# Keeping stacked K and v of a two-layer Perceiver in SBUF from pass A to pass B

**Trace summary.** The page is one execution under the profiler, slowest core; times in us unless marked ns, Lnnn a source line. Parts: engine busy times, 40 slices in busy tenths (PEclk is TensorE's granted clock), DMA queues, the critical chain, the costliest instruction groups (busy, mean ns, idle before and its releaser), DMA issues. The chain is left out here.

```text
span 382.8 us, 8837 instructions
## 1 busy us (share of the span) xinstructions
PE 315.2 (82%) x3430; PEld 194.6 (51%) x3430; DVE 242.6 (63%) x415; ACT 172.7 (45%) x233; POOL 69.1 (18%) x69
## 2 busy tenths in 40 slices
PE   2698798668976699779997978867598999988996
PEld 1485565116654466535466655521376776643343
DVE  2379889893022111256546999999598999845444
ACT  1735435005866557532321444430097999800220
POOL 2634435800000000040420444440000000000000
PEclk9989989556999869998999999995589999998999
DMA  7787776990899989795009288975039899890000
GB/s 232 178 227 182 206 193 144 278 258 1 190 249 235 227 198 253 277 333 114 2 16 250 66 233 227 239 180 150 1 77 237 206 236 241 324 412 8 2 0 6
DMA packets 29447, 67.83 MB, mean 177 GB/s; under 512 B 3431, under 2 KB 24039, under 8 KB 28904
## 3 DMA queue, kind: packets, MB, share of 16 engines
q1 hardware_dynamic: 29416, 67.41, 65.6%
HBM read 25.49 MB, written 0.03 MB: 67 GB/s over the span
## 5 line engine op out<-in xcount | busy, mean ns | idle before, releaser
L1070 PE MATMUL PS<-kstack,qstack 96*128 96x448 bf16 x224 | 71.2, 412 | 25.7 <-DMA kstack<-kparts 11.8
L1125 PE MATMUL PS<-qstack,kstack 99*128 99x128 bf16 x784 | 65.2, 232 | 10.6 <-DMA kstack<-kparts 7.7
L1100 PE MATMUL PS<-probs,v_c_or_b 128*9 128x64 f32 (+1 forms) x1568 | 65.0, 286 | 7.9 <-DMA v_c_or_b<-w 6.9
L578 ACT ACTIVATE probs<-PS 128x1024 f32<-128x1024 f32 x49 | 49.7, 1024 | 43.9 <-PE PS L1125 34.1
L578 ACT ACTIVATE probs<-kfr 128x1024 f32<-128x1024 f32 x49 | 51.4, 1057 | 29.5 <-DVE kfr L729 23.4
L691 DVE TENSOR_REDUCE row_max<-PS 128x896 f32 (+1 forms) x56 | 57.4, 1083 | 9.7 <-PE PS L1070 9.4
L685 DVE CUSTOM_DVE_ANT_0 masked_out<-PS,mask_c,run_max 128x896 bf16<-128x896 f32 x56 | 60.8, 1146 | 3.9 <-issue 3.3
L1125 PEld LDWEIGHTS PS<-qstack,kstack 99*128 99x128 bf16 x784 | 48.6, 104 | 23.2 <-issue 11.3
L729 DVE TENSOR_TENSOR kfr<-PS,mask_t 128x1024 f32<-128x1024 f32 x49 | 55.9, 1213 | 5.1 <-PE PS L1125 5.1
L1100 PEld LDWEIGHTS PS<-probs,v_c_or_b 128*9 128x9 f32 (+1 forms) x1568 | 37.2, 100 | 29.0 <-ACT probs L578 7.0
L1070 PEld LDWEIGHTS PS<-kstack,qstack 96*128 96x128 bf16 x224 | 15.6, 103 | 59.3 <-DVE run_max L685 25.0
(11 more groups left out here) (179 smaller groups left out, 228.8 us busy)
## 6 DMA issues: line engine op xcount, KB each, us to landing
kstack<-kparts SPq DMA_DIRECT2D x144, 224.0 KB, 4.2
v_c_or_b<-w SPq DMA_DIRECT2D x14, 504.0 KB, 6.3
ctx_c<-ctx_t SPq DMA_DIRECT2D x14, 448.0 KB, 4.7
kparts<-f1w SPq DMA_DIRECT2D x1, 4608.0 KB, 20.4
w<-f0w SPq DMA_DIRECT2D x1, 4096.0 KB, 13.3
kfr<-mask_in SPq DMA_DIRECT2D x14, 224.0 KB, 7.1
w<-f1w SPq DMA_DIRECT2D x1, 2304.0 KB, 10.0
kfr<-mask_cols SPq DMA_DIRECT2D x7, 224.0 KB, 7.7
```

Source lines behind the costliest of these rows:

```text
L578: nc.scalar.activation(probs[:, b, :], src, ACT.Exp, scale=SCALE).then_inc(p_ready, 1)
L1070: ins = nc.tensor.matmul(PS[:, 2 + 2 * (u % 2) + h, 0:HC], qstack[0:NR, u, :, :].rearrange("p a b -> p (a b)"), kstack[0:NR, par, u, h * H ...
L1100: ins = nc.tensor.matmul(PS[32 * j:32 * j + k, 4, oc], weights[:, wc], moving[:, mc], start=False, stop=True, skip_group_check=True)
L1125: ins = nc.tensor.matmul(PS[:, banks.start + h, 128 * (u % 4):128 * (u % 4 + 1)], kstack[0:NS, par, u, k * T:(k + 1) * T], qstack[0:NS, u, ...
```

**Starting point.**

| what | value |
|---|---|
| profiled execution, time / span | 384.96 us / 382.8 us |
| TensorE busy | 315.2 us (82%) |
| VectorE / ScalarE / GpSimd busy | 242.6 / 172.7 / 69.1 us |
| mean granted clock, as a share of full speed | 0.902 |
| first score matmul of pass B, layer 0 | 88.0 us |
| matmuls in the windows from 90 to 160 us | 1130 of the 1176 of that pass B |
| TensorE waiting on `kstack<-kparts`, in pass A / pass B | 11.8 / 7.7 us |
| TensorE waiting on `v_c_or_b1<-w12` | 6.9 us |
| spreading DMAs `kstack<-kparts` | 144, of 224 KB, 4.2 us to land |

**Computes.**

```python
q = (ln(x) @ Wq).reshape(64, 16, 8)          # 16 heads of 8
k = (ctx @ Wk).reshape(6272, 16, 8)
v = (ctx @ Wv).reshape(6272, 16, 8)
s = einsum('lhd,shd->hls', q, k) / sqrt(8)
s = where(mask == 0, -1e9, s)                # layer 1 only
x = x + (softmax(s) @ v) @ Wo + bo
x = x + self_attention(ln(x))
x = x + mixture_of_experts(ln(x))            # 8 experts, top 1, then 16 + 2 shared, top 2
```

**Modification.**

`kstack` gets an area for each of the 7 chunks, and `v_all` gets its own memory. Pass B reads both directly; its 60 spreading DMAs and its 14 copies of v are gone, as are the copies of mask slices. Expert weights lie in the areas of finished chunks, and are loaded during pass B. Parts of K are now kept for two chunks instead of all; ScalarE waits for the spreading of chunk c - 2 before it writes them. The rows of ones in the stack come by DMA instead of a memset. Mask conversion in layer 0 is no longer tied to TensorE's tiles. Chunk loops are written out. `shift` gets 6 and 10 filler matmuls of 512 columns.

```diff
-        kparts = sb("kparts", [128, 3, S], BF16)
-        kstack = sb("kstack", [128, 2, NP, C], BF16)
+        kstack = sb("kstack", [128, NC, NP, C], BF16)
+        late = kstack[:, 4:7, :, :].rearrange("p a b c -> p (a b c)").bitcast(F32)
+        w12 = late[:, 0:W0]
+        kparts = sb("kparts", [128, 3, 2, C], BF16)
-        v_all = w12[:, 0:NT * NV]
+        v_all = sb("v_all", [128, NT * NV])
...
+            def load_ones(first):
+                sp.dma_start(kstack[NR:NS, first:NC, :, :].rearrange("p a b c -> p (a b c)").bitcast(U32),
+                             ones_in[:, first * NP * C // 2:]).then_inc(ones_sem, 16)
...
                     sp.wait_ge(k1_ready, split)
-                        sp.wait_ge(a_ps, scored)
-                    restack(at, par, (0,))
-                        load_mask(at, par)
+                    restack(c, (0,))
                     sp.wait_ge(k2_ready, split)
-                    restack(at, par, (1,))
+                    restack(c, (1,))
...
-                def chunk_b(c, par, half):
-                    sp.wait_ge(s_ps, tiles)
-                    restack(at, par)
-                    if l == 0:
-                        load_raw(at, at_t, par)
-                    sp.wait_ge(pv_done, tiles)
-                    load_v(at_v, par)
-                over_later_chunks(sp, chunk_b)
                 if l == 0:
-                    sp.dma_start(w12[:, :], f0w12).then_inc(w0_sem, 16)
+                    for c in range(2, NC):
+                        sp.wait_ge(mask_ready, c - 1)
+                        load_raw(c)
+                        if c == 4:
+                            sp.wait_ge(s_ps, 3 * CT)
+                            sp.dma_start(w12, f0w12).then_inc(w0_sem, 16)
+                            sp.dma_start(late[:, W0:W0 + E0 // 2 * H0], b1_in).then_inc(b1_sem, 16)
...
+                    if h == 0:
+                        if c >= 2:
+                            act.wait_ge(ks_in[c - 2], STACKED * (l + 1))
-                    nc.scalar.activation(kparts[:, 0, bass.ds(c * C + a, b - a)], kf[:, par, a:b],
+                    nc.scalar.activation(kparts[:, 0, par, a:b], kf[:, par, a:b],
...
             def shift(l):
                 pe.wait_ge(v_ready, 2 * NC * (l + 1))
+                stay_busy(6, 6)
                 pe.wait_ge(mpart_ready, l + 1)
                 nc.tensor.matmul(PS[0:3 * NP, 7, 0:2 * L], mpart[:, :, :].rearrange("p k u -> p (k u)"), identb[:, :],
                                  start=True, stop=True).then_inc(shift_ps, 1)
+                stay_busy(10, 4)
...
+                def values(t):
+                    at = (area(t // CT) * CT + t % CT) * NV
+                    pe.wait_ge(p_ready, NT * l + t + 1)
+                    pv(v_all[:, at:at + NV], probs[:, t % 3, :]).then_inc(pv_done, 1)
+                pe.wait_ge(ones_sem, 16 * (l + 1))
+                pe.wait_ge(shift_in, 16 * (l + 1))
+                for t in range(NT):
+                    if t + ahead < NT:
+                        scores(t + ahead)
+                    values(t)
```

More of the change, by code:

```diff
@@ L93, with perceiver @@
 PV += [(j, slice(108 + 9 * j, 117 + 9 * j), slice((12 + j) * L, (13 + j) * L), slice(3 * L, 4 * L)) for j in range(4)]
-def perceiver(nc, x_in, ctx_t, mask, mask_cols, wq_in, b1_in, mats_in, rows_in, cons_in, f0w12, f1w13, f1w2, out):
+def perceiver(nc, x_in, ctx_t, mask, mask_cols, wq_in, b1_in, mats_in, rows_in, cons_in, f0w12, f1w13, f1w2, ones_in, out):
     ctx = ExitStack()
@@ L118, in perceiver @@
         shift_rows = sb("shift_rows", [3 * NP, 2 * L], BF16)
[L121 removed]
+        kstack = sb("kstack", [128, NC, NP, C], BF16)
+        late = kstack[:, 4:7, :, :].rearrange("p a b c -> p (a b c)").bitcast(F32)
+        middle = kstack[:, 2:4, :, :].rearrange("p a b c -> p (a b c)").bitcast(F32)
+        w12 = late[:, 0:W0]
+        b1 = late[:, W0:W0 + E0 // 2 * H0].rearrange("p (a n) -> p a n", n=H0)
         w1 = w12[:, 0:E0 * H0].rearrange("p (e h) -> p e h", e=E0)
         w2 = w12[:, E0 * H0:].rearrange("p (e d) -> p e d", d=D)
[L124 removed]
+        w2s = middle[:, 0:NE1 * K1 * D].rearrange("p (e d) -> p e d", d=D)
         x = sb("x", [L, D])
@@ L133, in perceiver @@
         ctx_c = sb("ctx_c", [128, 2, C])
-        kfr = sb("kfr", [128, 4 * C])
-        kf = kfr[:, 0:2 * C].rearrange("p (b c) -> p b c", b=2)
-        kr = kfr[:, 2 * C:4 * C].rearrange("p (b c) -> p b c", b=2)
-        kparts = sb("kparts", [128, 3, S], BF16)
-        kstack = sb("kstack", [128, 2, NP, C], BF16)
+        kf = sb("kf", [128, 2, C])
+        kparts = sb("kparts", [128, 3, 2, C], BF16)
+        kspace = kparts[:, :, :, :].rearrange("p a b c -> p (a b c)").bitcast(F32)
+        probs = sb("probs", [128, 3, NH * L])
+        flat = probs[:, :, :].rearrange("p a b -> p (a b)")
         valid_ident = sb("valid_ident", [L, L])
         qb1 = sb("qb1", [NR, NP * L], BF16)
[L142 to L146, removed]
+        q_rest = flat[:, 1536:2048]
+        qb2 = flat[:, 1280:1536].bitcast(BF16)
+        wq = middle[:, NP * C // 2:NP * C // 2 + NP * NR]
+        open_row = flat[0:NP, 1536:2048].rearrange("p (u l) -> p u l", l=L)
         qstack = sb("qstack", [128, NP, 2, L], BF16)
@@ L176, in perceiver @@
         aoT = sb("aoT", [D, L])
-        qk = sb("qk", [L, 2 * D])
-        rope_a = sb("rope_a", [L, 2 * D])
-        rope_b = sb("rope_b", [L, 2 * D])
+        rope_a = flat[0:L, 2048:2304]
+        rope_b = flat[0:L, 2304:2560]
+        qk = flat[0:L, 2560:2816]
         qkT = sb("qkT", [D, 2, L])
-        kbd = scratch[:, 0:NH * L].rearrange("p (h l) -> p h l", h=NH)
+        kbd = flat[:, 2048:3072].rearrange("p (h l) -> p h l", h=NH)
         sa_negm = sb("sa_negm", [128, NP])
-        shifted = scratch[:, NH * L:NH * L + NP * L]
+        shifted = flat[:, 512:1024]
         sa_probs = probs[:, 0, 0:NP * L]
@@ L227, in perceiver @@
         ctx_in = [sem("ctx_in_even"), sem("ctx_in_odd")]
-        ks_in = [sem("kstack_in_even"), sem("kstack_in_odd")]
+        ks_in = [sem(f"kstack_in_{c}") for c in range(NC)]
+        ones_sem = sem("stack_ones_loaded")
         raw_in = [sem("mask_raw_in_even"), sem("mask_raw_in_odd")]
-        mc_in = [sem("mask_in_even"), sem("mask_in_odd")]
-        v_in = [sem("v_in_even"), sem("v_in_odd")]
         v_ones_ready = sem("v_ones_ready")
@@ L262, in perceiver @@
         x_final = sem("x_final")
-        ALL, LATER = ((NC + 1) // 2, NC // 2), ((NC - 1) // 2, NC // 2 - 1)
+        ALL = ((NC + 1) // 2, NC // 2)
         def ctx_loads(par, ph, half):
             return (ph // 2) * ALL[par] + half + 1
[L273 to L292, removed]
         def written_out(step):
@@ L300, in known, with area @@
             return isinstance(c, int) and c == value
[L304 to L308, removed]
+        STACKED = 16 * len(TERMS)
+        def area(c):
+            return NC - 1 - c
         def v_bank(l, c):
@@ L332, in load_ctx @@
             def load_ctx(at, par):
-                sp.dma_start(ctx_c[:, par, :], ctx_t[:, bass.ds(at, C)]).then_inc(ctx_in[par], 16)
+                sp.dma_start(ctx_c[:, par, :], ctx_t[:, at:at + C]).then_inc(ctx_in[par], 16)
             load_ctx(0, 0)
-            sp.dma_start(wq[:, :], wq_in[0]).then_inc(wq_sem, 16)
+            sp.dma_start(wq, wq_in[0]).then_inc(wq_sem, 16)
             load_ctx(C, 1)
@@ L359, in load_raw @@
+            def load_raw(c):
+                at, at_t, par = area(c) * C, c * CT * L, c % 2
                 for half in range(2):
-                    sp.dma_start(mask_raw[L * half:L * (half + 1), par, :],
-                                 mask[:, bass.ds(at, C)]).then_inc(raw_in[par], 16)
-                sp.dma_start(mask_raw_t[:, par, 0:CT * L], mask_cols[:, bass.ds(at_t, CT * L)]).then_inc(raw_in[par], 16)
+                    sp.dma_start(mask_raw[L * half:L * (half + 1), par, :], mask[:, at:at + C]).then_inc(raw_in[par], 16)
+                sp.dma_start(mask_raw_t[:, par, :], mask_cols[:, at_t:at_t + CT * L]).then_inc(raw_in[par], 16)
@@ L364, in _ @@
             for l in range(2):
[L365 to L372, removed]
-                    sp.wait_ge(k1_ready, split)
[L375 to L379, removed]
-                        sp.wait_ge(a_ps, scored)
-                    restack(at, par, (0,))
[L383 to L390, removed]
-                        load_mask(at, par)
-                    settled()
+                for c in range(NC):
+                    split = 2 * c + 2 * NC * l + 2
+                    if c == 1 and l == 0:
+                        sp.wait_ge(qrep_ps, 1)
+                        load_ones(0)
+                    if c == 4 and l == 1:
+                        sp.wait_ge(y_ps, E0 // 2)
+                        sp.wait_ge(qrep_ps, 2)
+                        load_ones(3)
+                    sp.wait_ge(k1_ready, split)
+                    restack(c, (0,))
@@ L407, in _ @@
[L407 to L412, removed]
```

(192 more changed lines are left out.)

96 lines of the change are left out of this document (18 added, 78 removed).

**Effect.** Change in run time: -1.1%.

The changed kernel takes 379.4 us (376.98 to 381.3, 4 runs) against 383.89 us before (382.85 to 385.02, 4 runs): a ratio of 0.9886, 95% interval 0.9844 to 0.9928. It is faster, by 1.1%, and outside the range of 353 to 370 us. The profiled execution took 381.3 us, its span is 379.5 us.

What follows compares the result with a forecast made beforehand. The prediction took the DMA to hold layer 0's pass B, TensorE and VectorE almost level in layer 1's, and VectorE's maxima as pass A's floor: 383.2 - 14.5 - 3 + 1.5 - 5 = 362 us, 353 to 370 in 8 cases of 10.

Steps and rivals of the forecast that it cites:

- Layer 0's pass B: Layer 0's pass B, held by the DMA, falls from 73 us to 58 to 59: about 14.5 us less.
- Layer 1's pass B: Layer 1's pass B, 60.6 us with a slow opening of score matmuls, falls to about 57.5: 3 us less.
- The fillers: Filler matmuls in the shift keep the clock up but may delay pass B in each layer: 1.5 us more.
- Pass A: In pass A spreading no longer waits for a free area: 4 us less in layer 0, 1 in layer 1.
- The way to the other side: Written-out loops need more code fed: some fifteen stalls of about 2 us on TensorE's path would give 392 us.

**Why the prediction was wrong.**

The main cause of the measured outcome: the change's own new transfer, the rows of ones loaded by DMA into three partitions, takes back 18.4 us of the some 23 that the rest of it wins. With the ones written by GpSimd's memset, and all else as changed, the kernel took 361.0 us instead of 379.4 (383.9 before); with the same bytes loaded at the same places in the queue, but into 48 partitions, it took 361.1.

- **Layer 0's pass B: right.** It was said to be held by the DMA traffic of spreading and copying, and to fall by 14.5 us to 58 or 59. It fell by 14.8, from 73.6 to 58.8 us. TensorE gets through 217 matmuls in 10 us instead of 168, and its waits in this stage of the kernel before, 5.6 us for spread stacks and 6.9 for copied v, are gone. The 3 to 4 us that it allowed above 49 tiles of 1.12 us were for filling and a slow first stretch; the first scores ran at full pace instead, and an idle stretch of 1.66 us at 141.85 us and a granted clock of 0.50 behind it (from 144 to 146 us) took their place, so the exact size owes something to luck.
- **Layer 1's pass B: right in size, the reason in part.** The prediction said 3 us less, 57.5 us, and named as its reason that the first scores would run at full pace. The stage went from 60.7 to 58.0. The opening gave 1.3 of that (the second tile's product with v starts 4.15 us after the first score instead of 5.46); TensorE's waits of 2.1 us there for spread stacks, which the prediction did not name, are gone too.
- **The fillers: small, as said, but the sign is open.** They were charged with 1.5 us. Without them (ones by memset) the kernel took 362.6 us against 361.0, with intervals that overlap; in layer 0 they delay the first scores by 0.77 us, and the granted clock at these is 1.00 instead of 0.50, so that the first 24 take 1.51 us instead of 2.72.
- **Pass A: the step that failed.** The prediction counted a gain of 4 us in layer 0 and 1 in layer 1, because spreading no longer waits for a free area. It weighed only the transfers that go away and those in pass B, "nobody in pass B waits for" them, and gave the new load of ones no term at all. That load stands in pass A, in the same queue, right ahead of a stack that TensorE needs. The stretches with pass A in them became 10.1 and 5.3 us longer, with two waits of 10.66 and 6.13 us for stacks behind the loads. Without the loads, VectorE idles 5.6 us before layer 0's maxima (9.7 in the kernel before, 19.6 in the changed one) and 2.6 before layer 1's (3.9 and 9.2). That is 4.1 and 1.3 us less idle time than before, but the stretches themselves, fillers included, became only 1.4 and 1.7 us shorter (86.6 us instead of 88.0, 111.7 instead of 113.4): 3.1 us, where the prediction has 5 less 1.5 for the fillers. The direction was right, the split of 4 and 1 was not. Another 1.2 us came from the rest of the kernel, which has no term in the sum. That the kernel without the loads takes 361.0 us, so near to the forecast of 362, owes something to misses that cancel.
- **The way to the other side: not what happened.** Stalls from feeding written-out code were named, some fifteen of 2 us. No row gave their number or length. In the two passes B of the changed kernel TensorE has one idle stretch for which the profile shows no releaser, 1.66 us at 141.85 us; with the loads gone it is still there, 1.65 us at 130.54 us, and what causes it is not shown. With the loops still written out and the loads gone the kernel is 6.2% faster than before, so written-out code was not what cost the 18 us.

How a load of 294 KB comes to cost that much: into three partitions its packets ran for 13.1 us, three at a time, and with each partition's row cut into 16 pieces still for 8.5 us; into 48 partitions the same 48 pieces took 1.8 us. While the cut load was under way, the DMA engines counted as 64 to 102% busy and moved 17 to 29 GB/s in the windows from 22 to 30 us; beside the uncut one they moved 84 to 154 GB/s in the windows from 22 to 34 us. What stands behind the load in the queue is late with it: in the changed kernel one stack of 224 KB landed 18.86 us after its issue, where 4.2 us is the median before. The waiting also let the granted clock fall to 0.50 of full speed, that is to 1.2 GHz, in the windows from 32 to 36 us, when TensorE had nothing to do, so the first scores after the wait ran slow as well (four in 1.68 us, where four took 0.93 us at 227.74 us, at a granted clock of 1.00). For layer 1's load, 6.7 us in three packets, no run parts the narrow destination from the few packets.

The Trainium skill, page "SBUF — State Buffer", section "Door 1: The DMA port swizzle", says that the bandwidth of a DMA depends on how many of 16 ports its partitions reach; by its table partitions 96 to 99 all lie on one port, and one port is good for some 27 GB/s. The loads into partitions 96 to 98 agree in size: 294 KB in 13.1 us and 168 KB in 6.7 us are 23 and 26 GB/s. The load cut into 48 pieces went through in 8.5 us, at some 36 GB/s by its packet records, which is above the page's figure. By the page's figure the 294 KB would take about 11 us (an estimate from that page). No run here tells a port's limit from that of a single partition: three partitions on three different ports were not tried.

The Trainium skill, page "DMA: Bandwidth & Descriptors", section "Why a DMA increments its semaphore by 16 and not by 1", has the number of DMA engines follow from the slowest dimension, which makes three engines of the load as changed. The packets agree, three at a time. Giving it 16 pieces per partition, which took effect in layer 0 alone, moved the kernel's time by no more than the runs differ (379.9 against 379.4 us). Layer 0's wait fell from 10.66 to 6.80 us, but its pass B ended only 0.7 us earlier (156.27 against 156.93 us), so the number of engines alone was not what cost there; for layer 1 it stays open.

**What to carry to other kernels.**

When a change removes traffic, list what it adds to the same queue, and who waits behind each new transfer. Price a transfer by the partitions that it reaches as well as by its bytes: a few rows of constants into three partitions made TensorE wait 11 us for a stack of 96 partitions, and a memset of the same rows on GpSimd, which is 0% of the chain that ended last, brought the kernel to 361.0 us. A busy DMA share with few GB/s beside it can be the sign, as with the load cut into 48 packets (64 to 102% busy at 17 to 29 GB/s): the engines are held up, and what comes behind them is late. After cutting a transfer finer, look at its packets: one of the two loads here was not cut by it.

**What the runs showed of the hardware.**

- Into three partitions, 96 to 98, 294 KB took 13.1 us in six packets, three at a time, and 8.5 us in 48 packets; into 48 partitions the same 48 packets took 1.8 us. Cutting the narrow load finer made it shorter, and the kernel no faster (379.9 against 379.4 us).
- A row that is given in 16 adjoining pieces need not go as 16 packets: with rows of 100,352 bytes it did (packets of 6,272 bytes), with rows of 57,344 bytes each went as one packet.
- While the load of 48 packets was under way, the DMA engines counted as busy (share 0.89 at 22 GB/s), and packets of 1,792 bytes that belong to other transfers, to other partitions, took 1.15 us on average instead of 0.13. Beside the uncut load they took 0.26 us, and a stack of 224 KB took 18.86 us to land.
- GpSimd writes 3 x 3,584 words in 3.08 us (eleven times here), so that seven areas take 21.6 us, longer than the load's 13.1 us, and yet this was the faster way: GpSimd is 0% of the chain that ended last in that run.
